# Graph layer of a four-layer attention kernel: h W formed token-major, A applied to it in 32-bit tiles

## What was changed

h W + bW is now formed first, with tokens on the partitions (step wh: 512 columns, two heads at a time), as plain 32-bit values (WH). A is a 64x64 matrix for each board and head, kept as plain 32-bit values, two boards side by side on the partitions, and is multiplied with WH in tiles of 64 rows (step av). The scores use plain 32-bit copies of h (HTF, by ScalarE) and of the query rows (E, not split; heads 0 and 2 evicted by ScalarE, 1 and 3 by VectorE) in tiles of 128x64. The steps h, a, ah and hp go. The row terms are spread over the heads by four ScalarE operations, not by one on GpSimd, and enter the scores by one matmul a board. Step ha sums all heads of one half of the tokens in one run. VectorE, not GpSimd, adds ha to x. PSUM banks and SBUF places are assigned anew, and ORDER has new lags (49, 57, 48 and 46 become 43, 40, 45 and 38 for TensorE, ScalarE, VectorE and GpSimd) and new merge lists. Ahead of the loop, bW is spread over 128 partitions once (BWB).

```diff
 # the order of the graph layer's steps
-                     ("r", L2, 0)] + [("e", L2, h) for h in range(H2)]
-                    + [("h", L2, 0), ("s2", L2, 0), ("s2", L2, 1), ("a", L2, 0), ("a", L2, 1), ("ah", L2, 0), ("ah", L2, 1),
-                       ("hp", L2, 0), ("hp", L2, 1), ("ha", L2, 0), ("hp", L2, 2), ("ha", L2, 1), ("hp", L2, 3),
-                       ("hf", L2, 0), ("ha", L2, 2), ("ha", L2, 3), ("hf", L2, 1), ("hat", L2, 0), ("hat", L2, 1),
-                       ("g", L2, 0), ("g", L2, 1), ("sum", L2, 0)])
+                     ("r", L2, 0)] + [("e", L2, 0), ("r4", L2, 0)] + [("e", L2, h) for h in range(1, H2)]
+                    + [("wh", L2, 0), ("wh", L2, 1), ("s2", L2, 0), ("s2", L2, 1), ("wh", L2, 2), ("wh", L2, 3),
+                       ("av", L2, 0), ("av", L2, 1), ("ha", L2, 0), ("ha", L2, 1), ("hf", L2, 0), ("hat", L2, 0),
+                       ("hat", L2, 1), ("hf", L2, 1), ("g", L2, 0), ("g", L2, 1), ("sum", L2, 0)])
 # TensorE
+                elif k == "wh":
+                    t, pair = divmod(i, 2)
+                    if t == 0:
+                        pe.wait_ge(sm[("e_act", "e_dve")[i]], v.two[0])
+                    else:
+                        pe.wait_ge(sm["wh_sb"], v.four[i - 2])
+                    m = M_W + 2 * pair
+                    split3(bank(s, WH_BANKS[i]),
+                           [(HT[s][:, 0, c, t * P:t * P + P], HT[s][:, 1, c, t * P:t * P + P],
+                             WHI[:, m:m + 2, c, :], WLO[:, m:m + 2, c, :]) for c in range(DC)]).then_inc(sm["wh_ps"], 1)
                 elif k == "s2":
-                    for c in range(DC):
-                        mm(o, keys(0, c), wide(0, c)[:, cols], c == 0, False)
-                        mm(o, keys(1, c), wide(0, c)[:, cols], False, False)
-                    for c in range(DC):
...
-                        mm(o, keys(0, c), wide(1, c)[:, cols], False, False)
...
-                    mm(o, SELR[:, 3, :], R4[s][:, i * 512:i * 512 + 512], False, True
-                       ).then_inc(sm["s2_ps"], 1)
+                    if i == 0:
+                        pe.wait_ge(sm["e_act"], v.two[1])
+                        pe.wait_ge(sm["e_dve"], v.two[1])
+                        pe.wait_ge(sm["r4_ready"], n)
+                        alone(pe)
+                        for b in range(NB):
+                            t, e = divmod(b, 2)
+                            mm(bank(s, S2_BANKS[t])[:, 0:TOK], SELR[:, 3 + e, :], R4[s][:, b * TOK:b * TOK + TOK],
+                               e == 0, False)
+                    for c in range(DC):
+                        for e in range(2):
+                            b = 2 * i + e
+                            last = mm(bank(s, S2_BANKS[i])[SQ * e:SQ * e + SQ, 0:TOK], HTF[s][:, c, b * SQ:b * SQ + SQ],
+                                      E[s][:, c, b * TOK:b * TOK + TOK], False, c == DC - 1)
+                    last.then_inc(sm["s2_ps"], 1)
+                elif k == "av":
+                    pe.wait_ge(sm["wh_sb"], v.four[2 * i + 1])
+                    if i == 0:
+                        pe.wait_ge(sm["tanh"], v.two[1])
+                    pe.wait_ge(sm["at_f"], v.two[i])
+                    alone(pe)
+                    for m in range(H2 * DC):
+                        h = m // DC
+                        for e in range(2):
+                            last = mm(bank(s, AV_BANKS[i][e])[:, m * SQ:m * SQ + SQ],
+                                      WH[s][SQ * e:SQ * e + SQ, i, m * P:m * P + P],
+                                      A[s][SQ * e:SQ * e + SQ, i, h * SQ:h * SQ + SQ], True, True)
+                    last.then_inc(sm["av_ps"], 1)
-                elif k == "a":
-                    for j, part in enumerate(("at_hi", "at_lo")):
-                        pe.wait_ge(sm[part], v.two[i])
-                        last = mm(bank(s, i), SELR[:, 0, :], AT[s][:, j, i, :], j == 0, j == 1)
-                elif k == "ah":
-                    for c in range(DC):
...
-                        split3(bank(s, 2 * (1 - i) + c), [(CT[s][:, 0, at:at + P], CT[s][:, 1, at:at + P],
-                                                           AT[s][:, 0, i, :], AT[s][:, 1, i, :])]
-                elif k == "hp":
...
-                            mm(o, WHI[:, M_W + i, c, oc * P:oc * P + P], part(wide(0, c)), c == 0, False)
-                            mm(o, WLO[:, M_W + i, c, oc * P:oc * P + P], part(wide(0, c)), False, False)
-                        mm(o, ROWS[:, i * D + oc * P:i * D + oc * P + P], part(RS[s][:, :]), False, False)
...
-                            last = mm(o, WHI[:, M_W + i, c, oc * P:oc * P + P], part(wide(1, c)), False, c == DC - 1)
 # ScalarE
+                    for c in range(DC):
+                        act.wait_ge(sm["hT_lo"], norm_halves(L2, v)[c])
+                        fn(HTF[s][:, c, :], bank(s, H_BANKS[c])[:, 0:TOK], ACT.Relu).then_inc(sm["hT_f"], 1)
...
+                elif k == "r4":
+                    act.wait_ge(sm["r_lo"], n)
+                    for h in range(H2):
+                        last = fn(R4[s][:, :].rearrange("p (b h q) -> p b h q", h=H2, q=SQ)[:, :, h, :],
+                                  RS[s][:, :].bitcast(F32).rearrange("p (b q) -> p b q", q=SQ), ACT.Copy, scale=HEADS[:, h:h + 1])
+                    last.then_inc(sm["r4_ready"], 1)
-                elif k == "e":
+                elif k == "e" and i % 2 == 0:
...
+                elif k == "av":
+                    act.wait_ge(sm["av_ps"], v.two[i])
+                    for e in range(2):
+                        fn(ct_view(CTH[s], i, e), av_bank(s, i, e), ACT.Relu).then_inc(sm["ct_hi"], 1)
 # VectorE
-                elif k == "e":
-                    dve.wait_ge(sm["e_hi"], v.four[i])
+                elif k == "e" and i % 2 == 1:
+                    dve.wait_ge(sm["e_ps"], v.four[i])
                     for oc in range(DC):
-                        stt(e_view(s, 1, oc, i), e_bank(s, E_BANKS[i], oc), CVEC[:, oc, i:i + 1],
-                            e_view(s, 0, oc, i).bitcast(F32), ALU.add, ALU.subtract).then_inc(sm["e_lo"], 1)
+                        last = ts(e_view(s, oc, i), e_bank(s, E_BANKS[i], oc), CVEC[:, oc, i:i + 1], None, ALU.add)
+                    last.then_inc(sm["e_dve"], 1)
+                elif k == "wh":
+                    t, pair = divmod(i, 2)
+                    at = slice(pair * 512, pair * 512 + 512)
+                    dve.wait_ge(sm["wh_ps"], v.four[i])
+                    tt(WH[s][:, t, at], bank(s, WH_BANKS[i]), BWB[:, at], ALU.add).then_inc(sm["wh_sb"], 1)
 # GpSimd
-                elif k == "r":
-                    pool.wait_ge(sm["r_lo"], v.once)
-                    nc.gpsimd.tensor_tensor(
-                        R4[s][:, :].rearrange("p (b h q) -> p b h q", h=H2, q=SQ),
...
```

More of the change, by code:

```diff
@@ L79, in constants @@
             c[rows, at:at + SQ] = np.where(masks[HEADS_AT[0][pair][half]], 0, MASKED)
-    c[:, C_ONES + np.array([0, 1, 32])] = 1
-    c[0:4, C_SEL1:C_SEL1 + P] = 0
+    c[0:2, C_SELB:C_SELB + P] = 1
     c[2:4, C_SEL1:C_SEL1 + P] = 1
@@ L88, in constants @@
         c[rows, C_HEADS + rows - part] = 1
-        c[rows, C_RT:C_RT + P] = 1
+        for half in range(2):
+            at = C_RT + P * half + SQ * half
+            c[rows, at:at + SQ] = 1
     c[:, C_HALF] = -0.5
@@ L95 @@
 H_BANKS, O_BANKS, Y_BANKS = (0, 3), (2, 0), (2, 3)
-E_BANKS, HEAD_BANKS, G_BANKS, HAT_BANKS = (2, 3, 0, 1), (3, 1), (0, 1), (3, 2)
+E_BANKS, WH_BANKS, S2_BANKS, AV_BANKS = (2, 3, 0, 1), (2, 3, 2, 3), (0, 1), ((0, 1), (2, 3))
+HA_BANKS, G_BANKS, HAT_BANKS = (0, 1), (2, 3), (0, 1)
 ORDER = {
[5 rows of a table removed]
-    "act": (57, (
[4 rows of a table removed]
-    "dve": (48, (
[4 rows of a table removed]
-    "pool": (46, (
[4 rows of a table removed]
[5 rows of a table added]
+    "act": (40, (
[4 rows of a table added]
+    "dve": (45, (
[4 rows of a table added]
+    "pool": (38, (
[4 rows of a table added]
 }
@@ L194, in build @@
         T1 = RAWM[:, R_WT:R_WT + H2, :, :]
-        RAWR = sb("raw_rows", [P, H2 * D], F32, scope)
+        RAWR = BWB
         RAWRH = HT[0][:, :, :, :].rearrange("p j c k -> p (j c k)")
         RAWC = sb("raw_consts", [P, CST], F32, scope)
[L198 to L201, removed]
+        A1 = XN[0][:, 0:DC * H2].rearrange("p (c h) -> p c h", c=DC)
+        S0M = XN[0][0:RH, 16:16 + H2]
+        BPAD = XN[1][:, 0:DC * RH].rearrange("p (c r) -> p c r", c=DC)
+        UPAD = XN[1][:, P:P + DC * RH].rearrange("p (c r) -> p c r", c=DC)
         scope.close()
         scope = ExitStack()
-        Q, K, V, PR, PTS, OT, R4 = ([] for _ in range(7))
+        Q, K, V, PR, PTS, OT = ([] for _ in range(6))
         for s in range(SLOTS):
@@ L211, in build @@
             OT.append(sb(f"oT{s}", [P, 2, DC, TOK], F32R, scope))
-            sb(f"pad_a{s}", [P, 1536], F32, scope)
-            R4.append(sb(f"row_terms{s}", [P, 1024], F32R, scope))
-            sb(f"pad_b{s}", [P, 2048], F32, scope)
```

(140 more changed lines are left out.)

77 lines of the change are left out of this document (14 added, 63 removed), and 34 rows, old and new, of the table ORDER.

## The program it belongs to

```python
Wh = jnp.einsum('bni,hoi->bhno', h, W) + bW[None, :, None, :]
e = jnp.einsum('bhno,hop->bhnp', Wh, attn)
scores = jnp.einsum('bhnp,bhmp->bhnm', e, Wh)
A_mat = jnp.tanh(jnp.where(adj[:, None, :, :], scores, 0.0))
hp = jax.nn.relu(jnp.einsum('bhnm,bhmo->bhno', A_mat, Wh))
cat = jnp.transpose(hp, (0, 2, 1, 3)).reshape(hp.shape[0], hp.shape[2], -1)
ha = cat @ A_w.T
hf = h @ fc_w.T
coeff = jax.nn.sigmoid(hf @ g1_w.T + ha @ g2_w.T + gbias)
return hf * coeff + ha * (1.0 - coeff)
```

## Baseline

| | before |
|---|---|
| time, median of 3 | 2185.01 us (2180.72 to 2186.92) |
| profiled execution: time, span | 2187.6 us, 2185.4 us |
| granted TensorE clock, mean | 0.972 |
| TensorE matmuls, busy | 1998.1 us, 91%, 21228 instructions |
| TensorE weight loads, busy | 1805.9 us, 83% |
| VectorE | 1444.6 us, 66%, 3769 instructions |
| ScalarE | 1151.1 us, 53%, 3862 instructions |
| GpSimd | 192.0 us, 9%, 203 instructions |

### Its profile

The page is one execution under the profiler, slowest core; times in us unless marked ns, Lnnn a source line. Parts: engine busy times, 40 slices in busy tenths (PEclk is TensorE's granted clock), DMA queues, the critical chain, the costliest instruction groups (busy, mean ns, idle before and its releaser), DMA issues.

```text
span 2185.4 us, 53025 instructions
## 1 busy us (share of the span) xinstructions
PE 1998.1 (91%) x21228; PEld 1805.9 (83%) x21228; DVE 1444.6 (66%) x3769; ACT 1151.1 (53%) x3862; POOL 192.0 (9%) x203
## 2 busy tenths in 40 slices
PE   6699999999999999999999999999999999999997
PEld 5588888888888888888888888888888888888886
DVE  3376676676676666667666667667667666666763
ACT  3354555554554555554555555555455455555452
POOL 0000011001011100001100001100100110000100
PEclk8699999999999999999999999999999999999998
DMA  5000000000000000000000000000000000000000
GB/s 179 1 2 12 12 12 11 11 2 12 12 12 12 11 2 12 12 12 12 11 2 12 12 12 12 11 11 2 12 12 12 12 11 2 12 12 12 11 6 5
DMA packets 40607, 30.28 MB, mean 14 GB/s; under 512 B 15664, under 2 KB 40240, under 8 KB 40432
## 3 DMA queue, kind: packets, MB, share of 16 engines
q1 hardware_dynamic: 40432, 27.48, 4.4%
HBM read 19.08 MB, written 8.39 MB: 13 GB/s over the span
## 4 chain that ended last, share of the span: by engine, by line
PE 61%; issue 16%; DVE 13%; ACT 4%; POOL 4%; DMA 2%; SPq 0%; DVEq 0%; POOLq 0%; ACTq 0%
PE ps L440 55%; PE ps L508 4%; POOL small L413 3%; DVE small L934 2%; DVE xn L952 2%; PE ps L584 2%; ACT probs L791 1%; DVE x L1031 1%; DMA x<-x 1%; DVE wide L1056 1%; DVE f L1065 1%; DVE small L941 1%; POOL x L426 1%; DVE aT L873 1%; ACT f L827 1%
## 5 line engine op out<-in xcount | busy, mean ns | idle before, releaser
L440 PE MATMUL ps<-hT,w_hi 128*128 128x256 f32 x2560 | 499.8, 287 | 8.1 <-ACT hT L766 7.9
L440 PEld LDWEIGHTS ps<-hT,w_hi 128*128 128x128 f32 x2560 | 412.0, 190 | 22.1 <-ACT hT L766 16.7
L791 ACT ACTIVATE probs<-probs,small 128x64 f32<-128x64 f32 x1024 | 341.9, 338 | 33.5 <-DVE small L1012 31.4
L440 PE MATMUL ps<-hT,w_lo 128*128 128x256 f32 x1280 | 336.8, 284 | 0.0
L440 PE MATMUL ps<-w_hi,hT 128*128 128x256 f32 (+1 forms) x1024 | 249.0, 312 | 0.0
L440 PEld LDWEIGHTS ps<-hT,w_lo 128*128 128x128 f32 x1280 | 243.6, 190 | 2.7
L413 POOL TENSOR_TENSOR small<-small,consts 128x2 f32<-128x2 f32 x128 | 88.6, 692 | 1717.1 <-DVE small L944 1717.1
L440 PE MATMUL ps<-wide,w_hi 128*128 128x256 f32 x1024 | 213.2, 285 | 0.2
L440 PE MATMUL ps<-w_hi,oT 128*128 128x256 f32 x768 | 185.5, 307 | 28.1 <-DVE oT L873 28.1
L791 ACT ACTIVATION_READ_ACCUMULATOR probs<-probs,small 128x1 f32 x1024 | 195.1, 191 | 0.0
L440 PEld LDWEIGHTS ps<-w_hi,hT 128*128 128x128 f32 x1024 | 175.3, 188 | 8.4
(11 more groups left out here) (123 smaller groups left out, 4341.6 us busy)
## 6 DMA issues: line engine op xcount, KB each, us to landing
raw_mats<-mats SPq DMA_DIRECT2D x8, 1024.0 KB, 11.9
x<-x SPq DMA_DIRECT2D x32, 256.0 KB, 2.9
out<-xn SPq DMA_DIRECT2D x32, 256.0 KB, 3.0
adj<-adjq SPq DMA_DIRECT2D x64, 16.0 KB, 2.0
adjT<-adjt SPq DMA_DIRECT2D x64, 8.0 KB, 2.1
raw_consts<-board_consts SPq DMA_DIRECT2D x1, 451.5 KB, 3.1
raw_rows<-rows SPq DMA_DIRECT2D x1, 256.0 KB, 4.6
bias_cols<-cols SPq DMA_DIRECT2D x1, 6.0 KB, 3.1
```

The costliest lines, as they stand in the source:

```text
L440: return nc.tensor.matmul(o, lhsT, rhs, start=start, stop=stop, skip_group_check=True)
L791: last = fn(p, p, ACT.Exp, bias=ROWMAX[s][:, row:row + 1], accum_out=ROWSUM[s][:, row:row + 1])
```

## Timing with the edit

New time over old: 0.950, so faster.

The kernel after takes 2072.55 us (median of 4 runs, 2067.96 to 2080.55), the kernel before, beside it, 2182.89 us: a ratio of 0.950, 95% interval 0.946 to 0.953, 110 us less. The profiled execution has a span of 2070.9 us at a mean granted clock of 0.981; before, it was 2185.4 us at 0.972.

What follows compares the result with a forecast made beforehand. TensorE, busy 91% of the span, was taken as the bound: 3.4 us saved a group, 110 us over 32 groups, a third given back to waits, 75 us net, so 2110 us, range 2040 to 2180.

Steps and rivals of the forecast that it cites:

- Its direction: Whole kernel: faster, with a chance of 0.80; no change 0.06, slower 0.14.
- The price of the tile products: A with h W and score products on TensorE, priced by tile area: 43 ns and 172 ns each, 2.8 and 1.4 us a group.
- Its other terms: TensorE's list per group: 13.9 us removed; added 5.8 us for h W at 0.24 us a product, 0.5 us for row terms.
- The fear that half-array tiles do not overlap: Tile products on TensorE cost 88 ns and 0.35 us, new list 14.7 us a group, near 2230 us; chance of slower 0.14.
- A third given back to waits: TensorE's waits: softmax and new serial steps become more exposed, taking back a third of 110 us, leaving 75 us net.
- the row terms as four more ScalarE operations that stay hidden: ScalarE: four new operations, against four evictions of 0.47 to 0.48 us lost on each engine, should stay hidden under TensorE.

## Looking back

### Why the prediction was right or wrong

The prediction was 2110 us, with a range from 2040 to 2180; 2072.55 us was measured. Its direction and its bound held: TensorE's list sets the time. When 60 us of further products of h W were added to the kernel after, and nothing else, it took 74 us more. Two of its steps missed, in opposite directions.

**The price of the tile products.** The prediction took the time of a tile by its area from dense 64x64 tiles: 43 ns for a product of A with h W and 0.172 us for a score product, 3.4 us saved a group, 110 us in all. In the kernel after they cost 60 ns and 0.235 us; what was added is 12.2 and not 10.5 us a group, and the list lost 66 us. Its other terms held: 0.24 us for a 512-column product, 13.9 us forecast for what was removed (14.2 measured). The fear that half-array tiles do not overlap was true of one kind. With neighbouring products put on the same row half, a step of A with h W took 3.39 in place of 2.00 us, so row halves do overlap; the scores, on column halves, took 2.00 in place of 1.95 us, so they never did, and cost 0.235 us a product even so, not the 0.35 feared.

**A third given back to waits.** The prediction expected waits to grow where TensorE has less work, and took off 35 us. In sum they shrank: the waits for softmax and for the head outputs of attention grew, by 2 and 9.5 us, but time in which TensorE stood fell by 24.9 us in all, and unchanged products ran 23.5 us faster. So 66 us became 110. That the time lies inside the range is in part luck: the list was counted 44 us too high, and standing time and pace came out some 80 us better than forecast.

**What was not in the sum: GpSimd.** The prediction counted the row terms as four more ScalarE operations that stay hidden, which they did, and did not ask what GpSimd's operations had been holding up. In the kernel before, GpSimd's addition of ha to x ran beside VectorE's normalising pair 31 times, and the pair took 1.67 us in place of 0.74, 29 us in all, with TensorE waiting at its end. With the addition and the row terms put back on GpSimd, the kernel after took 2138.75 us, 66 us more; with the row terms alone, 2118.16 us, 46 us more. In that last kernel slow pairs account for 24 us; the rest is TensorE's clock, which falls behind gaps (mean 0.970 in place of 0.981, busy time 23.6 us longer). The 66 us are not what the relief of GpSimd gained in the change: with both put back, 15 of GpSimd's powers start 2.89 us late behind the addition, and in the kernel before none did.

**The main cause.** TensorE has 66 us less to do and waits less for the normalised input of the layers (17.3 in place of 47.6 us); and it spends about 79 in place of 122 us at the lower clock. 66 us of list, 23.5 of pace and 24.9 of standing time are the 114.5 us between the two spans. The wait is shorter in part because VectorE's pair no longer runs beside GpSimd's addition: with that addition moved in the kernel before and nothing else, the wait fell to 29.6 us, and the rest of its fall came with the rest of the change. These are readings of traces; that the length of the list and GpSimd's operations each move the time of the kernel after is shown by the runs.

**What stays open.** The parts do not add up one by one: about 60 us of products added to the kernel after cost 74 us, and GpSimd's two operations put back cost 66 us, more than the gain together. Under the turns of before the same two operations cost 17 us (2294.06 against 2276.90 us), and in the kernel before, with its own turns, moving the addition to VectorE changed nothing (0.9995, 0.9986 to 1.0005): TensorE stood 17 us less, and its busy time rose by 13 us at a lower clock (0.964 in place of 0.972). And the turns are a condition of the gain: the kernel after with the turns of before took 2276.90 us, slower than the kernel before. What the best turns for the old list with GpSimd relieved would give was not tried, so no share can be given to the turns, nor one to GpSimd's relief.

### What to carry to other kernels

Where TensorE sets the time, price a shorter list by the start-to-start pace of products of the very same shape, and look at the clock behind every gap: 24 us of delay cost 46 us in one kernel here, 15 us cost 13 in another, and taking 29 us of delay away gained nothing in a third. Look at what the least busy engine runs at the moment when the path passes through its neighbour: GpSimd was 9% busy, and two of its operations, 3.2 us a group, cost 66 us where the turns had no place for them, and 17 us under other turns. An interleaving of two streams belongs to the list for which it was made; change the list and lay it out again before the verdict.

### What the runs showed of the hardware that was not expected

- Tiles on the two row halves of the array overlap (64 rows by 128 columns, 64 columns moved, neighbours in two PSUM banks: 2.00 us for 32 products, 3.39 us when neighbours share a half and a bank); 32-bit products on the two column halves (128 by 64, 256 columns moved, one bank) do not (1.95 and 2.00 us for 8 products).
- A plain 32-bit score product, over 128 rows and 64 columns of the array, leaves two records and takes 0.235 us for 256 columns moved, while three products of split values take 3 x 0.12 us.
- TensorE's clock fell to 0.50 not only behind gaps but also behind a run of single tiles in which the profile shows the engine busy all the time (2.50 of 2.50 us just ahead of the fall).
- VectorE's normalising pair (sources in SBUF) was held up by 0.93 us beside a GpSimd operation of 1.27 us and by about 1.5 us beside one of 1.91 us. A VectorE operation that reads PSUM (the low part of the query rows in the kernel before) ran beside the same row-term operation 32 times at its usual length (0.47 to 0.49 us each).
